# Rows written out, row 0's start reordered, deviations of the next row by a GpSimd power, halved exponentials in units 6 and 7

## The edit

Every engine's loop over rows 0 to 2 is written out. In rows 0 to 2 the variance of the next row is copied with the epsilon added by VectorE, and GpSimd raises it to the power -0.5, in place of ScalarE's square root and VectorE's reciprocal; the pieces for row 0 itself and for the later norms (`rest`) stay as they were. The first exponential of units 6 and 7 is made in two halves of 512 columns, each with its signal. In row 0: the loads of the second part of `wmod` and of chunk 1 change places, and the gate columns are computed earlier; chunk 2's low part comes after unit 1's maxima, and the late chunk and the stacked tails come inside units 1 and 4; the stacking transfers of tile 3 are issued by SyncE; unit 1's keys are spread by VectorE from the stacked tile's copy; GpSimd begins unit 0's queries earlier; ScalarE loads the exponential's table during the projections; TensorE makes unit 0's first shifted scores before unit 1's maxima are transposed.

```diff
+        half_down = sb("half_down", [P, S // P])
-        stacked = [signal(f"stacked{i}", PARTS * GQ * 16) for i in range(4)]
+        stacked = [signal(f"stacked{i}", PARTS * GQ * 16, before=-PARTS * GQ * 16 * (i == 3)) for i in range(4)]
+        first_stacked = signal("first_stacked", 0)
...
 # SyncE
+            sp.dma_start(wm_parts[0][:, :, other_cols], wm_parts[1][:, :, other_cols]).then_inc(wmod_loaded[1].sem, 16)
             load_chunk(1)
-            sp.dma_start(wm_parts[0][:, :, other_cols], wm_parts[1][:, :, other_cols]).then_inc(wmod_loaded[1].sem, 16)
...
             stack_parts(sp, 1, (0,))
+            sp.wait_ge(chunk_lo[3].sem, 1)
+            sp.wait_ge(rope_hi.sem, 4)
+            stack_parts(sp, 3, (0, 2), first_stacked)
+            sp.wait_ge(rope_lo.sem, 4)
+            stack_parts(sp, 3, (1,), first_stacked)
             sp.wait_ge(chunk_lo[2].sem, 1)
             stack_tile(sp, 0, 2, 0)
-            sp.wait_ge(chunk_lo[3].sem, 1)
...
 # every engine
-            with sp.Fori(0, B - 1) as row:
-                row_steps(row, False)
-            row_steps(B - 1, True)
+            for row in range(B):
+                row_steps(row, row == B - 1)
...
 # GpSimd
+            def inverse_root(n, row):
+                pool.wait_ge(front.std_ready.sem, front.std_ready.count(row, n + 1, 1))
+                nc.gpsimd.tensor_tensor(front.rstd[:], front.std[:], half_down[:], ALU.pow)\
+                    .then_inc(front.rstd_ready.sem, 1)
...
                     if u:
                         spread_values(row, u, 0)
+                    if not last and u == 5:
+                        inverse_root(0, row)
...
                 if not last:
+                    inverse_root(1, row)
                     rope_cos(row, 0, 1)
...
             spread_values(0, 0, 0)
-            spread_keys(0, 1, 0)
-            pool.wait_ge(chunk_lo[5].sem, 1)
-            pool.wait_ge(rope_lo.sem, 4)
-            units_begun(0, 0)
-            pool.wait_ge(chunk_lo[3].sem, 1)
-            stack_tile(nc.gpsimd, 0, 3, 0)
+            pool.wait_ge(rope_done.sem, 4)
+            spread_queries(0, 0, 0)
+            pool.wait_ge(k_spread.sem, 2)
+            spread_keys(0, 2, 0)
+            unit_begun(0, 1, 0)
...
 # ScalarE, row_steps
-                    if not last and u == 5:
-                        deviation(front, row, 0, 1)
...
-                        nc.scalar.activation(prob[a], slot(("s2", n)).rearrange("p a s -> p (a s)"),
-                                             ACT.Exp, scale=SCALE).then_inc(exp_done.sem, 1)
+                        scores = slot(("s2", n)).rearrange("p a s -> p (a s)")
+                        if u + AHEAD >= UNITS and a == 0:
+                            nc.scalar.activation(prob[a][:, 0:S], scores[:, 0:S], ACT.Exp, scale=SCALE)\
+                                .then_inc(exp_half.sem, 1)
+                            nc.scalar.activation(prob[a][:, S:2 * S], scores[:, S:2 * S], ACT.Exp, scale=SCALE)\
+                                .then_inc(exp_done.sem, 1)
+                        else:
+                            nc.scalar.activation(prob[a], scores, ACT.Exp, scale=SCALE).then_inc(exp_done.sem, 1)
+                        if row == n == 0:
+                            max_to_rows(0, 1, 0)
...
+                    if row == 0:
+                        if u == 0:
+                            act.wait_ge(rope_hi.sem, 4)
+                            high_parts(3)
+                            high_parts(2)
+                        elif u == 1:
+                            chunk_high(LATE_CHUNK)
+                        elif u == 4:
+                            tails_stacked()
...
-                if not last:
-                    deviation(front, row, 1, 1)
...
 # ScalarE, ahead of row 0's units
-            chunk_high(1)
             front_squares(0, 1, 0)
             deviation(front, 0, 1, 0)
+            act.wait_ge(chunk_loaded[1].sem, 16 * len(chunk_runs(1)))
+            for k in range(2):
+                at = TAIL + CHUNKS[1][0] + k * 2 * S
+                nc.scalar.copy(w_hi[:, at:at + 2 * S], stages[1][:, k * 2 * S:(k + 1) * 2 * S])\
+                    .then_inc(chunk_hi[1].sem, 1)
...
             copy_qk(0, 1, 0)
+            nc.scalar.preload_act_table(ACT.Exp)
             rope_high(0, 0, 0)
...
+            max_to_rows(0, 0, 0)
             high_parts(1)
-            max_to_rows(0, 0, 0)
             high_parts(0)
             rope_high(0, 3, 0)
-            chunk_high(LATE_CHUNK)
-            (high_parts(2), high_parts(3) and the stacked tails stood here)
-            max_to_rows(0, 1, 0)
...
 # VectorE
+            def variance(n, row):
+                dve.wait_ge(front.square_mean.sem, front.square_mean.count(row, n + 1, 1))
+                nc.vector.tensor_scalar(front.std[:], bank[:, front.where, 0:S // P], EPS, None, ALU.add)\
+                    .then_inc(front.std_ready.sem, 1)
...
+            def second_keys():
+                dve.wait_ge(high_back[1].sem, GQ * 16)
+                dve.wait_ge(k_spread.sem, 1)
+                nc.vector.tensor_tensor(k_wide[:, 1], k_high[:, 0, P:2 * P].bitcast(F32)
+                                        .unsqueeze(1).broadcast_to([P, GH, P]),
+                                        head_of[:].unsqueeze(2).broadcast_to([P, GH, P]), ALU.mult)\
+                    .then_inc(k_spread.sem, 1)
...
                 for u in range(UNITS):
+                    if not is_last and u == 5:
+                        variance(0, row)
                     if u + AHEAD < UNITS:
                         unit_max(row, u + AHEAD, 0)
+                    if row == 0 and u == 2:
+                        chunk_low(LATE_CHUNK)
...
-                        elif u == 5:
-                            inverse(front, row, 0, 1)
...
-                    inverse(front, row, 1, 1)
+                    variance(1, row)
...
             chunk_low(0)
-            chunk_low_part(1, first_half)
+            other_columns_copied()
+            other_columns()
             inverse(front, 0, 1, 0)
-            chunk_low_part(1, second_half)
+            chunk_low_half(0)
             front_rms(0, 0)
-            other_columns_copied()
+            chunk_low_half(1)
             chunk_low(5)
             chunk_low(3)
-            other_columns()
-            chunk_low(2)
             dve.wait_ge(trig_loaded.sem, 16)
             rope_sin(0, 0, 0)
...
             rope_add(0, 3, 0)
+            second_keys()
             rope_low(0, 3, 0)
             unit_max(0, 1, 0)
-            chunk_low(LATE_CHUNK)
+            chunk_low(2)
...
 # TensorE
-                    pe.wait_ge(exp_done.sem, exp_done.count(row, n + 1))
+                    halves = u + AHEAD >= UNITS and a == 0
+                    if halves:
+                        pe.wait_ge(exp_half.sem, exp_half.count(row, u + AHEAD - UNITS + 1))
+                    else:
+                        pe.wait_ge(exp_done.sem, exp_done.count(row, n + 1))
                     for j in range(2):
+                        if halves and j:
+                            pe.wait_ge(exp_done.sem, exp_done.count(row, n + 1))
...
+                if row == 0:
+                    shifted_scores(0)
                 max_transposed(row, 1, 0)
                 for u in range(UNITS):
                     for a in range(2):
-                        shifted_scores(2 * u + a)
+                        if row or u or a:
+                            shifted_scores(2 * u + a)
...
-            mean_squares(front, 0, 1, 0)
-            spread_rstd(front, 0, 1, 0)
             pe.wait_ge(wmod_loaded[1].sem, 16)
             pe.wait_ge(mod_steps.sem, 1)
             modulate(range(2 * KT, 6 * KT), 0)
+            mean_squares(front, 0, 1, 0)
+            spread_rstd(front, 0, 1, 0)
```

More of the change, by code:

```diff
@@ L332, in adaln_kernel @@
         lora_hi = signal("lora_hi", 4)
+        powers_set = signal("powers_set", 1)
+        exp_half = signal("exp_half", 2)
         lora_lo = signal("lora_lo", 4)
@@ L391, in half_stacked, with stack_parts @@
             for i in (2 * half, 2 * half + 1):
-                engine.wait_ge(stacked[i].sem, stacked[i].count(row, PARTS * GQ * 16, ahead))
-        def stack_parts(engine, i, parts):
+                if i == 3 and row + ahead == 0:
+                    engine.wait_ge(first_stacked.sem, PARTS * GQ * 16)
+                else:
+                    engine.wait_ge(stacked[i].sem, stacked[i].count(row, PARTS * GQ * 16, ahead))
+        def stack_parts(engine, i, parts, done=None):
             half, is_k = i // 2, i % 2
@@ L402, in stack_parts @@
                     engine.dma_start(dest[32 * part:32 * part + 32, half * GQ + gq, :].bitcast(F32),
-                                     src[32 * gq:32 * gq + 32, :].bitcast(F32)).then_inc(stacked[i].sem, 16)
+                                     src[32 * gq:32 * gq + 32, :].bitcast(F32))\
+                        .then_inc((done or stacked[i]).sem, 16)
```

(74 more changed lines are left out.)

## What the kernel has to compute

```python
mod = (silu(c) @ wmod).reshape(4, 6, 1, 256)       # sa, ca, ga, sb, cb, gb for each batch row
ga, gb = sign(ga) * max(|ga|, 0.25), ...
h = layernorm(x) * (1 + ca) + sa                   # x: 4 x 512 x 256
# block attention: 32 heads of 8, rope on q and k, 4 blocks of 128 positions, causal inside a block
q, k, v = split(rmsnorm(h) @ w_qkv.T);  a = softmax(mask(rope(q) @ rope(k).T / sqrt(8))) @ v
y = h + a @ w_o.T
y = y + (silu(gate) * value) @ w_down.T            # gate, value = rmsnorm(y) @ w_up.T, 512 each
x = x + ga * y
h = layernorm(x) * (1 + cb) + sb
# gated feed-forward of 704 with 8 LoRA experts of rank 16, the two best of each token by softmax
x = x + gb * (base(h) + sum_e w_e * expert_e(h))
```

## Where the time went without the edit

| | us |
|---|---|
| median of 3 runs | 686.85 (686.75 to 688.66) |
| the profiled execution | 687.24, span 685.4 |
| TensorE busy (matmul) | 628.6 (92%) |
| VectorE busy | 407.0 (59%) |
| ScalarE busy | 328.4 (48%) |
| GpSimd busy | 196.6 (29%) |
| TensorE, 0 to 40 us | 24.5 busy of 40, granted clock 0.99 |
| TensorE, 40 to 56 us | 12.5 busy of 16, granted clock 0.71 |
| TensorE, 56 to 80 us | 21.8 busy of 24, granted clock 1.00 |
| TensorE, 130 to 206 us | 74.1 busy of 76, granted clock 1.00 |

### Profiler output for the unedited kernel

How to read it: one execution, slowest core, us unless ns; L and a number is a source line. 1 busy time by engine, 2 the same in 40 slices (tenths; PEclk the granted TensorE clock), 3 DMA queues, 4 the chain that set the end, 5 groups by cost and what they waited for, 6 DMA issues and landing times.

```text
span 685.4 us, 14577 instructions
## 1 busy us (share of the span) xinstructions
PE 628.6 (92%) x5784; PEld 421.3 (61%) x5784; DVE 407.0 (59%) x622; ACT 328.4 (48%) x484; POOL 196.6 (29%) x272
## 2 busy tenths in 40 slices
PE   4868999999998999999999998999999999869996
PEld 2634566667774555766784556656785566637772
DVE  2886553768557564568557554368656754447554
ACT  4544366267343457338442547436543444417441
POOL 1149750033014742024004763012201774000000
PEclk9988999999999999999999999999999999988998
DMA  9644100024011100005102200004302100000000
GB/s 336 211 108 110 33 2 2 1 57 130 1 46 50 62 3 1 2 20 134 32 12 52 94 2 2 2 0 100 85 1 61 63 2 3 1 0 1 1 1 31
DMA packets 16260, 31.77 MB, mean 46 GB/s; under 512 B 5060, under 2 KB 5828, under 8 KB 16068
## 3 DMA queue, kind: packets, MB, share of 16 engines
q1 hardware_dynamic: 14280, 27.20, 13.3%
q0 software_dynamic: 1536, 3.15, 1.8%
q10 hardware_dynamic: 384, 0.52, 0.3%
HBM read 12.99 MB, written 2.10 MB: 22 GB/s over the span
## 4 chain that ended last, share of the span: by engine, by line
PE 64%; DVE 11%; ACT 8%; SPq 7%; issue 6%; POOL 2%; DMA 1%; DVEq 0%; ACTq 0%; POOLq 0%
PE bank L1567 7%; SPq L402 7%; PE bank L1483 6%; PE bank L1375 5%; PE bank L1379 5%; PE bank L1376 5%; PE bank L1636 4%; PE bank L1511 3%; PE bank L1731 2%; PE bank L1545 2%; PE bank L1519 2%; PE bank L1733 2%; PE bank L1732 2%; ACT tile_f L769 2%; PE bank L1415 2%
## 5 line engine op out<-in xcount | busy, mean ns | idle before, releaser
L1092 DVE TENSOR_REDUCE neg_max<-bank 128x8 f32<-128x1024 f32 x64 | 77.7, 1223 | 54.9 <-PE bank L1511 54.5
L1280 DVE TENSOR_TENSOR arena<-arena,bank 128x512 f32<-128x512 f32 (+1 forms) x72 | 49.5, 688 | 72.9 <-ACT arena L821 70.7
L1375 PE MATMUL bank<-n_hi,w_lo 128*128 128x512 f32 x200 | 86.9, 434 | 5.0 <-ACT n_hi L786 2.8
L1483 PE MATMUL bank<-mask 128*128 128x512 bf16 x256 | 78.3, 388 | 6.7 <-ACT tile_f L769 3.6
L821 ACT ACTIVATE arena<-bank 128x512 f32<-128x512 f32 (+1 forms) x72 | 43.0, 598 | 82.2 <-PE bank L1733 47.1
L1379 PE MATMUL bank<-n_lo,w_hi 128*128 128x512 f32 x200 | 81.5, 408 | 0.4
L1376 PE MATMUL bank<-n_hi,w_hi 128*128 128x512 f32 x200 | 80.5, 402 | 0.0
L769 ACT ACTIVATE tile_f<-bank 128x1024 f32<-128x1024 f32 x64 | 64.0, 1022 | 30.0 <-PE bank L1545 29.8
L523 POOL TENSOR_TENSOR tile_f<-tile_f,const 128x512 f32<-128x512 f32 x16 | 21.4, 1340 | 160.9 <-ACT tile_f L696 160.9
L549 POOL TENSOR_TENSOR k_wide<-n_lo,head_of 128x512 fp32r<-128x512 f32 x31 | 35.6, 1151 | 108.6 <-DMA n_lo<-k_st 105.2
L570 POOL TENSOR_SCALAR arena_r<-q_st,const 100x512 fp32r<-100x512 f32 x96 | 64.8, 691 | 0.0
(11 more groups left out here) (170 smaller groups left out, 1188.5 us busy)
## 6 DMA issues: line engine op xcount, KB each, us to landing
q_st<-arena_r SPq DMA_DIRECT2D x96, 64.0 KB, 2.0
k_st<-arena_r POOLq DMA_DIRECT2D x48, 64.0 KB, 2.4
k_st<-arena_r SPq DMA_DIRECT2D x40, 64.0 KB, 2.0
h_next<-in_x SPq DMA_DIRECT2D x4, 512.0 KB, 3.9
tile_f<-in_x SPq DMA_DIRECT2D x4, 512.0 KB, 5.1
out<-arena SPq DMA_DIRECT2D x4, 512.0 KB, 3.5
n_lo<-k_st SPq DMA_DIRECT2D x24, 64.0 KB, 2.0
n_hi<-q_st SPq DMA_DIRECT2D x24, 64.0 KB, 2.0
```

Source lines behind the costliest of these rows:

```text
L1092: nc.vector.tensor_reduce(neg_max[:, 2 * a:2 * a + 2, MROW:KS], slot(("s1", n)).rearrange("p a (h s) -> p a h s", s=P), AX_X, ALU.max, neg ...
L1280: nc.vector.tensor_tensor(pair_tmp[n % 2][0:width], silu_out[n % 2][0:width], up, ALU.mult)\
L1375: nc.tensor.matmul(to, wl[:, at], n_hi[:, kt, :], start=kt == 0, stop=False)
L1483: nc.tensor.matmul(to, mask[:, 0, :], mask[:, which:which + 1, :].broadcast_to([P, GH, P]), start=True, stop=False)
```

## A guess before measuring

TensorE, busy in 92% of the span, was taken as the bound, so gains must come from its waits. Start 6.7, table loads 3.2 and loop 2.2 sum to 12.1 us, giving 674.8 us, range 670 to 681.

## Timing with the edit

Run time went down by 1.7%.

| | before | after |
|---|---|---|
| median of 4 runs, us | 686.80 (685.24 to 688.66) | 674.68 (674.55 to 675.88) |
| ratio, 95% interval | | 0.9834 (0.9813 to 0.9856) |
| the profiled execution, us | 687.24, span 685.4 | 675.88, span 674.0 |
| TensorE busy | 628.6 | 627.5 |
| ScalarE busy | 328.4 | 316.1 |

A forecast was written before the change was run, and what follows sets the result against it.

The forecast's parts named there:

- VectorE's order ahead of row 0's rope: Start of row 0: gate columns and chunk 2's tile moved away, first rope product from 35.03 to near 30.6, about 3.5 us.
- The transfers taken off GpSimd: Row 0's unit 1: SyncE takes over the key transfers GpSimd issued ahead of the values, 8.5 us becomes 6.1, 2.2 us gained.
- The earlier queries, second keys and table give about 1 more: Start of row 0: earlier queries, second keys on VectorE and exp table ahead of time, together about 1 us.
- the start's forecast 6.7 us: Start of row 0 in total: VectorE's order 3.5, transfers 2.2 and the earlier queries, keys and table about 1.
- Table loads: Unit 5, rows 0 to 2: square root's two loads of 1.28 us go, power fits GpSimd's slack of over 5; 3.2 us.
- the prediction's way to a slower kernel: GpSimd powers of 11 us hold unit 6's queries 6 us in three rows, about 696 us; slower given 0.06.
- The loop: Two iteration starts cost TensorE 2.6 us of waiting for nothing visible; written out, most goes, 2.2 us.
- Halved exponentials: Exponential pair: TensorE's second context starts on the pair's end; halving starts only the first context earlier, 0 us.

## Afterwards

### Why the prediction was right in its sum, and where its terms were off

The main cause of the gain is waiting time of TensorE taken away at three places. The largest is the start: up to unit 4 of row 0 TensorE runs 5.4 us earlier in the two profiled executions, 6.2 when traces with the same granted clock are compared, mainly because VectorE makes the first rope product 4.2 us earlier. Unit 5 of rows 0 to 2 gains 3.6 us, and the heads of rows 1 and 2 gain 3.0. The parts of this were tried one at a time: VectorE's order (3.9 us), the issuing of transfers (2.6), the power (6.4 in the changed kernel, 3.4 alone in the kernel before) and the loop (2.1 alone). The total was forecast as 12.1 us; it is 11.4 by the ratio (9.9 to 12.8) and 12.1 between the medians. Times inside a kernel are told by the start of a unit's first context product.

- **VectorE's order ahead of row 0's rope.** The prediction said that the gate columns and chunk 2's low part hold the first rope product at 35.0 us, and that moving them brings it to 30.6 and passes 3.5 us on. It came to 30.8. With only this order put back the kernel took 678.6 us instead of 674.7, 3.9 us. The mechanism was right and the size near.
- **The transfers taken off GpSimd.** The prediction gave 2.2 us to unit 1, from 8.5 to 6.1. It read this from shifted scores to shifted scores, and so measured it came true: 8.5 to 6.4. With the issuing put back on GpSimd the kernel took 677.2 us, 2.6 more, and TensorE waited 2.5 us for GpSimd's values. But from first contexts to first contexts unit 1 gains only 1.45 us, 7.8 to 6.4; 0.6 of the 2.1 is lost again ahead of unit 2's contexts, for the next reason.
- **"The earlier queries, second keys and table give about 1 more": this step missed.** With the granted clock alike, unit 0's contexts come 4.7 to 4.9 us earlier, where VectorE's order alone is worth 4.3 (with it put back, at the same low clock, they came 4.3 us later). That leaves about 0.5 us for these three together. None was tried alone, and even the 0.5 is not firm: with the stacking on GpSimd, also at the full clock, unit 0's contexts came 0.6 us later than with whole exponentials, 54.8 against 54.2. GpSimd begins unit 0's queries at 43.9 us instead of 49.95, but TensorE's waits in unit 0 hardly change: 1.9, 1.4 and 0.2 us before, 2.2 us for ScalarE's high part and 1.6 for GpSimd's queries after. And unit 2 gained nothing. The late chunk's high part, 1.74 us of ScalarE, now stands ahead of unit 2's exponentials and TensorE waits 0.7 us for them, so it still takes 7.0 us where a steady unit takes 6.1. So of the start's forecast 6.7 us, 6.2 came at like clock, and 5.4 between the two profiled executions.

```profile
64.47 1.74 ACT L674 CAST w_hi<-arena 128x1856 fp32r<-128x1856 f32 x1
66.24 1.94 ACT L803 ACTIVATE tile_f<-bank 128x1024 f32<-128x1024 f32 x2
...
67.32 0.60 PE L1533 MATMUL bank<-mask 128*128 128x512 bf16 x2 [0.71 <-ACT tile_f L803]
```

- **Table loads.** Forecast 3.2 us, with only unit 5's two loads on the path and the power hidden in GpSimd's slack. Unit 5 gained 1.22, 1.21 and 1.20 us, 3.6 in all, and the power alone in the kernel before gave 3.4 us. The power took 1.03 us for 512 values, so the prediction's way to a slower kernel, powers of 11 us each that hold unit 6's queries, did not arise. The loads take 1.28 us each and the next instruction follows within 0.02 us. In the changed kernel the square root costs more than this term: put back there it took 6.4 us, as row 0 alone lost 3.5: the two loads stand behind the stacked tails there, TensorE waits 1.7 us, and its granted clock falls to 0.58 for the next 3 us. The Trainium skill, ScalarE: Activation LUTs, section What ACT_TABLE_LOAD costs, adds a drain of about 1.38 us to the load; no such gap shows here on either side of the loads, so the measured 1.28 decides.
- **The loop.** Forecast 2.2 us from 2.6 us of waits. The heads of rows 1 and 2 gained 1.71 and 1.32 us, 3.0 together, and the written-out code mostly pays 0.6 to 1.1 us back in row 2, where TensorE stops inside a run of tiny products, for 0.69 us in the changed kernel and 1.12 with the loop written out alone. The prediction left that out, arguing from row 3, which was written out before and shows no such stop. With the loop written out alone the kernel took 684.0 us against 686.6. That a taken branch to code outside the two blocks held by the engine has to wait for a fetch of it is what the Trainium skill states in Runtime: NRT & Kernel Launch, section Instruction fetch mechanics; the waits of 1.51 and 1.11 us at the heads of the looped rows agree, though no row here shows the fetch itself. The same section has the cost of crossing a block of straight code "mostly hidden". If the stop in row 2 is such a crossing, it is not hidden behind products that start 12 ns apart; that is argued, not shown, and one of the six written-out kernels has the same TensorE instructions without the stop.
- **Halved exponentials: nothing, and nothing it was.** The prediction said that the second context starts on the end of the pair of exponentials, which halving does not move. With whole exponentials the kernel took 674.7 us, the same. In the kernel before, unit 6's second context starts 0.10 us behind that end, without a wait. With the halves the first context comes 0.36 us sooner, and the time goes back as a wait ahead of the second (0.17 us in unit 6, 0.23 in unit 7) and in the later end of the pair, 2.00 us after its start instead of 1.94.

That the sum came out so close is in part luck. In the two profiled executions the start gave 1.3 us less than forecast (0.5 at like clock) and the unforeseen stop cost about 0.9, and these were partly made up by unit 5 (0.4 more) and the row heads (0.8 more).

### What to carry to other kernels

Before taking a stage's time for a gain, name the wait that ends last in it and price the move by that wait; the terms for VectorE's order and for the table loads were read that way and came out within half a microsecond, and the one that was added for good measure gave at most about half of its 1 us. Halving a producer's instruction helps a consumer only if the end of the whole pair moves, not if only its first part comes sooner. A cheap piece of work that is moved off one engine's path (the late chunk here) has to be checked against what stands behind it in the new place. And before two traces are laid side by side, compare their granted clocks stretch by stretch: here the same start came 0.8 to 1.0 us later where the clock was low from 10 to 30 us.

### What the runs showed of the hardware

- A power of 128 x 4 values on GpSimd took 1.03 us (1017 to 1039 ns, six of them).
- Jumping back in a loop cost TensorE 1.51 and 1.11 us of waiting for nothing visible, and in another looped kernel 1.3 twice. Straight code had a stop, 0.56 to 1.12 us in five of six kernels, each time behind the 53rd of the same 64 products in row 2, and none in the sixth; its cause is not shown.
- TensorE's granted clock from 10 to 30 us differs between executions of the same start: 1.00 in the kernel before and about 0.6 and 0.5 with its loop written out; and 0.6 and 0.5 in the changed kernel and 1.00 with whole exponentials. At the low clock unit 0's contexts came 1.0 us later with the old start and 0.8 with the new one.
- With the square root back, a wait of TensorE of 1.68 us was followed by 3 us at a granted clock of 0.58, and the 64 context products took 3.4 us instead of 1.9. Waits of 1.65 and 2.51 us in two other kernels were followed by products at the full clock, so the length of one wait alone does not tell. The Trainium skill, TensorE: Matmul & The Clock Gate, section What's actually happening, has a cold state at 1.2 GHz and a warm one at 2.4; that agrees, as the groups of eight context products start 0.43 us apart in the slow stretch and 0.22 elsewhere.
